# Gate weights of two sequences as 48 rows of one operand, with one 128-wide product per expert, and the step orders rewritten

## The chip, the cores and the metric

The kernel runs on one core of one Trainium2 chip. The metric is device time of one execution in microseconds (us); a median over runs stands beside the time of the one execution that was profiled.

## What is computed

32 sequences of 512 token ids are looked up in a table of 32,000 rows (columns 192 to 255 of it, so 64 features a token). Two blocks follow, each on a layer norm of its input and each added back to it: a gated linear recurrence along the sequence with a 64x64 state, and a block of its own with causal attention and a mixture of eight experts, of which every token uses two. The part that the change touches is this one:

```python
probs = jax.nn.softmax(flat @ router_w.T, axis=-1)
tp, ti = jax.lax.top_k(probs, TOPK)
tp = tp / (jnp.sum(tp, axis=-1, keepdims=True) + 1e-09)
weights = jnp.sum(tp[..., None] * jax.nn.one_hot(ti, NE, dtype=flat.dtype), axis=1)
out = jnp.zeros_like(flat)
for e in range(NE):
    hh = jax.nn.silu(flat @ w1[e].T) * (flat @ w3[e].T)
    out = out + weights[:, e:e + 1] * (hh @ w2[e].T)
```

## The kernel before

The sequences are worked on in 16 pairs. With the features on the partitions, both sequences of a pair fill 128 partitions (64 and 64), and 512 tokens are the columns. Each engine runs a program of its own, and semaphores join them.

The work on a pair is cut into steps with a letter for the stage and a number: g (gates of the recurrence), m (its chunked matrix work), q (projections of the attention), b (attention), a (what follows it), e (router), h (first up product), x (gate weights spread over the features), c (up products of the experts), d (down products). `SKEW` says by how many iterations a stage trails: an iteration works on stage g of one pair, m and q of the pair before it, b and a of still earlier ones, and x, c, d of the pair four behind g. There are iterations 0 to 20; 0 to 5 and 16 to 20 are written out, 6 to 15 are a loop. m runs in iterations 2 to 17, c in iterations 5 to 20.

The order of the work is written by hand: `ORDER` is the order of the steps on TensorE (and on SyncE), `READ_ACT`, `READ_DVE` and `READ_POOL` are those on ScalarE, VectorE and GpSimd. An engine goes through its list strictly, and waits at a step for the semaphores that the step needs.

Steps that a reader and the prediction meet:

- e3 brings the gate weights (three bf16 pieces for each of eight experts) to the partitions of a PSUM bank; ScalarE copies them to `wT` (L822). Steps x0 to x7 on TensorE multiply them by the constant `sele`, so that each expert's weight of a token stands on all 64 features; VectorE reads that as `xg` (L1165).
- h0 and c0 to c11: TensorE multiplies `xh` by w1 (`xh,w`), ScalarE takes Silu into `sl` (L832; the table load for h0's Silu stands right ahead of it), TensorE multiplies `xg` by w3 (`xg,w`), VectorE multiplies the two into `hh` (L1172). Steps d multiply `hh` by w2 (`hh,w`).
- m0 and m1 transpose `kT` and `uT`; ScalarE copies them out as `ktok` and `utok` (L739). At m2 TensorE makes the products of m2 and m3 (`qT,kT`), at m4 those of m4 and m5 (`ktok,utok`), each pair into two PSUM banks in turn: `TWIN`. VectorE reads m2 and m3 as `atm` (L954) and m4 and m5 as `dlt` (L961). m6, m18 and m19 (L971) carry the state along, and m7 and m8 transpose it.
- b23 to b30 are the exponentials, b31 is the last product of attention; ScalarE copies its result to `yT` (L801). a32 and a33 transpose that (`ident,yT`), VectorE divides (`x`, L1073), and a34 transposes on (`ident,x`). b38 on ScalarE copies `qp` (L768). q1 to q3 are `hnT,wq` and `hnT,wk`.

A step that needs a PSUM bank for a short time is a tenant. A small picker goes through the tenants in the order of `ORDER` and gives each the bank that is free and was given out longest ago; where two were given out at one step, the lower number wins:

```python
for step in TENANTS:
    at = ORDER.index({"m3": "m2", "m5": "m4"}.get(step, step))
    free = [bank for bank in range(8) if not taken(bank, at)]
    BANK[step] = min(free, key=used.get)
    used[BANK[step]] = 100 + at
```

`before()` makes TensorE wait, ahead of a tenant's first product, until the bank's previous tenant has been read; `READ` says which semaphore and which count that is (`m2=[("atm", 1)]`, `m3=[("atm", 2)]`, `m5=[("dlt", 2)]`, `m0=[("ktok", 1)]`). For the second step of a twin this wait stands ahead of the first product into the second bank: at m4 that is the third of seven products.

Of the kernel before, what the change touches and what calls it, by code (L numbers as in the profile page):

```python
# [15 lines left out]
NH, NKV, HD = 4, 2, 16  # L16
NE, HID = 8, 170
# [7 lines left out]
PIECES = 3  # L25

def tower(nc, a):
    f32, bf16, i32 = mybir.dt.float32, mybir.dt.bfloat16, mybir.dt.int32
    ACT, AX = mybir.ActivationFunctionType, mybir.AxisListType.X  # L30
    pe, act, dve, pool, sp = nc.tensor, nc.scalar, nc.vector, nc.gpsimd, nc.sync
    ctx = ExitStack()

    def sb(name, shape, dt=f32):
        return ctx.enter_context(nc.sbuf_tensor(name, shape, dt))
# [4 lines left out]
    with ctx:  # L40
# [24 lines left out]
        w1 = sb("w1", [P, NCH, P])  # L65
        w3 = sb("w3", [P, NCH, P])
        w2 = sb("w2", [P, NCH, D])
        sele = sb("sele", [P, NE * D], bf16)
        idx = sb("idx", [P, NP * G], i32)
        idxc = sb("idxc", [P, G], i32)  # L70

# [65 lines left out]
        lg = sb("lg", [P, 15, G, NE])  # L137
        ls = sb("ls", [P, 12, G])
        wp = sb("wp", [P, G, PIECES, NE], bf16)
        wT = sb("wT", [P, 2, T], bf16)  # L140
        sl = sb("sl", [P, 2, 2, T])
        moT = sl[:, 0, 0, :]
        xsq = ab[:, 0, :].rearrange("p (g d) -> p g d", d=D)
# [6 lines left out]

        maskf = mn[:, 1, 0:2 * P]
        self32 = ab[:, 0, 0:NE * D]

        psum = ctx.enter_context(nc.psum_tensor("psum", [P, 8, T], f32))
        banks = [psum[:, i, :] for i in range(8)]
# [14 lines left out]

        ORDER = ("x0 x1 b38 a32 m0 g1 a33 b39 m1 b5 c0 m2 m3 c1 b40 m4 g2 c2 x2 x3 m5 d1 d2 m6 x4 g3 m18 x5 m19 d3 "
# [15 lines left out]
        MAXIMA = [(f"b{6 + 8 * b + 2 * t + x}", b, t, h, m) for b in range(2) for t in range(NT) for x in range(2)  # L190
# [236 lines left out]
        def _(_e):  # L427
            def mm(out, lhsT, rhs, start=True, stop=True, **k):
                return pe.matmul(out, lhsT, rhs, start=start, stop=stop, **k)  # L429
# [8 lines left out]
            def done(step, last):  # L438
                last.then_inc(s[PE_OF[step[0]]], 1)
# [32 lines left out]
            def program(it, stages):  # L472
                for step in [x for x in ORDER if x[0] in stages]:
# [108 lines left out]
                    if c == "b" and 23 <= k <= 30:  # L582
                        if k == 23:
                            pe.wait_ge(s["m_in"], upto("m_in", n, 16))
                            for name, value in behind(step, (0, 1, 5), it, stages):
                                pe.wait_ge(s[name], value)
                        if k == 24:
                            for name, value in before(step, 7, it, stages):
                                pe.wait_ge(s[name], value)
                        for u, (_, b, t, h, m) in [x for x in enumerate(EXPS) if x[1][0] == step]:  # L590
                            if u >= 3:
                                pe.wait_ge(s["pexp"], upto("pexp", n, u - 2))
                            w = T - t * P
                            both = min(m, 2)
                            for x in range(0, m, both):
                                mm(ering[u % 3][:, x * w:(x + both) * w], ks[:, b * NKV + (h + x) // 2, t * P:(t + 1) * P],
                                   qs[:, b * NH + h + x:b * NH + h + x + both, t * P:T], start=x == 0, stop=False,
                                   skip_group_check=True)
# [80 lines left out]
        def _(_e):  # L679
            act.wait_ge(loaded, 16 * LOADS)  # L680

            def program(it, stages):
                for step in [x for x in READ_ACT if x[0] in stages]:
# [611 lines left out]
def _host(x):  # L1295
# [10 lines left out]
    h = {}  # L1306
# [56 lines left out]
    for p in range(PIECES):
        for e in range(NE):
            z[p * NE + e, e, :] = 1.0
    h["sele"] = np.reshape(z, (P, NE * D))
# [18 lines left out]
```

## Time and profile before

| | |
|---|---|
| median of 3 runs | 1499.84 us (1498.64 to 1500.05) |
| the profiled execution | 1499.77 us |
| its span, first to last instruction | 1498.0 us |
| TensorE busy | 1324.9 us, 88% of the span |
| VectorE busy | 1101.6 us, 74% |
| ScalarE busy | 762.4 us, 51% |
| GpSimd busy | 653.0 us, 44% |
| mean granted TensorE clock | 0.955 |

The span is shorter than the execution's own time by 1.77 us, which lie outside the first and the last instruction. Busy shares are means over start-up, loop and tail, so they are read by stretch. In the names PE is TensorE, PEld its weight loads, DVE VectorE, ACT ScalarE, POOL GpSimd and SP SyncE.

### The profile page before, as it was taken

How to read it: one execution, taken by the hardware profiler on the slowest of the kernel's cores; microseconds unless marked ns; L12 is line 12 of the kernel's file. 1: busy time of each engine (PE TensorE's matmuls, PEld its weight loads, DVE VectorE, ACT ScalarE, POOL GpSimd, SP SyncE). 2: the span in 40 equal slices, each digit the busy share in tenths (PEclk: the TensorE clock that was granted, in tenths of full speed). 3: DMA queues.
4: the chain of work that ended last, by engine and by line, in shares of the span. 5: the costliest groups of instructions: out<-in, count | busy, mean ns of one | idle time of the engine just before them, and what ended most of it. 6: DMA issues, size and time to landing. Idle time of an engine off the chain costs nothing.

```text
span 1498.0 us, 25657 instructions
## 1 busy us (share of the span) xinstructions
PE 1324.9 (88%) x8082; PEld 597.3 (40%) x8144; DVE 1101.6 (74%) x2348; ACT 762.4 (51%) x1191; POOL 653.0 (44%) x1245
## 2 busy tenths in 40 slices
PE   0355777999999999999999999999999999999988
PEld 0233343444444444435344444444443534333322
DVE  2426667887888888787888888888878887848444
ACT  0333445556464737465655646483746564453532
POOL 4457374636445463536363644536353433321000
PEclk9855788999999999999999999999999999999989
DMA  4012030302011020302030201102020202020000
GB/s 125 7 8 51 6 55 2 56 2 59 6 39 23 19 44 8 54 8 54 7 55 1 57 6 32 29 19 44 8 54 8 49 3 55 3 55 4 6 8 7
DMA packets 39908, 42.58 MB, mean 28 GB/s; under 512 B 23040, under 2 KB 33664, under 8 KB 38272
## 3 DMA queue, kind: packets, MB, share of 16 engines
q1 hardware_dynamic: 35760, 37.71, 10.8%
q0 software_dynamic: 4096, 4.20, 3.6%
q8 instruction: 29, 0.48, 0.1%
q14 instruction: 23, 0.19, 0.1%
HBM read 27.87 MB, written 14.02 MB: 28 GB/s over the span
## 4 chain that ended last, share of the span: by engine, by line
PE 61%; DVE 20%; issue 8%; ACT 5%; POOL 3%; DMA 1%; SPq 1%; DVEq 1%; ACTq 0%; POOLq 0%
PE psum L429 57%; DVE hh L1172 4%; DVE nm L1047 3%; PE psum L435 3%; ACT pr L796 2%; DVE xg L1165 1%; PE psum L523 1%; DVE mt L988 1%; DVE st L887 1%; DVE uT L940 1%; DVE st L889 1%; SPq L382 1%; DVE mt L1003 1%; DVE mt L1012 1%; ACT sl L832 1%
## 5 line engine op out<-in xcount | busy, mean ns | idle before, releaser
L1172 DVE TENSOR_TENSOR hh<-psum,sl 128x1024 f32<-128x1024 f32 x192 | 234.4, 1221 | 118.3 <-ACT sl L832 57.5
L832 ACT ACTIVATE sl<-psum 128x1024 f32<-128x1024 f32 x192 | 196.2, 1022 | 210.6 <-PE psum L429 196.7
L1047 DVE TENSOR_REDUCE nm<-psum 128x1 f32<-128x384 f32 (+3 forms) x352 | 210.6, 636 | 41.8 <-PE psum L429 41.5
L429 PE MATMUL psum<-xh,w 64*128 64x512 f32 x768 | 218.4, 642 | 7.5 <-DVE x L1073 4.8
L429 PE MATMUL psum<-xg,w 64*64 64x512 f32 (+1 forms) x1024 | 207.5, 618 | 4.9 <-DVE hh L1172 3.3
L796 ACT ACTIVATE pr<-psum 128x512 f32<-128x512 f32 (+1 forms) x352 | 172.4, 565 | 52.4 <-PE psum L429 51.2
L429 PE MATMUL psum<-hh,w 128*64 128x512 f32 x768 | 189.8, 601 | 0.0
L429 PE MATMUL psum<-maskb,identb 128*128 128x128 bf16 (+2 forms) x704 | 174.4, 248 | 8.8 <-issue 4.7
L1213 POOL DMA_INDIRECT x<-in_table,idxc x128 | 122.8, 959 | 41.7 <-issue 39.6
L429 PE MATMUL psum<-qs,ks 128*128 128x512 bf16 (+2 forms) x354 | 108.3, 356 | 19.0 <-DMA qs<-mscr 7.5
L429 PE MATMUL psum<-ks,qs 128*128 128x128 bf16 (+3 forms) x480 | 109.9, 302 | 11.6 <-DVE nm L1047 8.7
L429 PE MATMUL psum<-xT,proj 128*128 128x512 f32 x192 | 112.6, 675 | 6.4 <-ACT xT L695 2.3
L429 PEld LDWEIGHTS psum<-xg,w 64*64 64x64 f32 (+1 forms) x1024 | 58.4, 160 | 118.7 <-issue 75.8
L357 POOL TENSOR_TENSOR mt<-mt 128x8 f32<-128x8 f32 (+1 forms) x96 | 19.8, 207 | 187.7 <-DVE mt L346 182.7
L1165 DVE TENSOR_TENSOR xg<-psum,xh 128x512 f32<-128x512 f32 x128 | 83.4, 683 | 24.7 <-PE psum L429 24.3
L429 PEld LDWEIGHTS psum<-ks,qs 128*128 128x128 bf16 x512 | 44.9, 101 | 136.3 <-DVE nm L1047 91.9
L429 PE MATMUL psum<-pr,va 128*32 128x512 f32 (+3 forms) x1024 | 97.2, 452 | 0.2 <-ACT pr L796 0.2
L1221 POOL TENSOR_TENSOR ek<-eexp,kT 128x512 f32<-128x512 f32 x16 | 20.3, 1269 | 157.9 <-ACT eexp L730 157.9
L429 PEld LDWEIGHTS psum<-xh,w 64*128 64x128 f32 x768 | 60.2, 187 | 62.9 <-issue 45.0
L429 PEld LDWEIGHTS psum<-qs,ks 128*128 128x128 bf16 x384 | 35.3, 99 | 112.9 <-ACT pr L796 54.8
L429 PEld LDWEIGHTS psum<-hh,w 128*64 128x64 f32 x768 | 48.2, 136 | 78.2 <-issue 65.3
L429 PEld LDWEIGHTS psum<-maskb,identb 128*128 128x128 bf16 x704 | 70.3, 100 | 19.9 <-issue 18.0
(224 smaller groups left out, 2286.1 us busy)
## 6 DMA issues: line engine op xcount, KB each, us to landing
qs<-qscr SPq DMA_DIRECT2D x32, 256.0 KB
qscr<-qp SPq DMA_DIRECT2D x16, 384.0 KB, 2.5
qs<-qscr SPq DMA_DIRECT2D x32, 128.0 KB
out<-ot SPq DMA_DIRECT2D x32, 128.0 KB, 2.0
kscr<-kp SPq DMA_DIRECT2D x16, 192.0 KB, 2.7
ks<-kscr SPq DMA_DIRECT2D x16, 192.0 KB
x<-in_table,idxc POOLq DMA_INDIRECT x128
ks<-kscr SPq DMA_DIRECT2D x16, 128.0 KB
```

The costliest lines, as they stand in the source:

```text
L357: pool.tensor_tensor(out=tiny[2], in0=tiny[4], in1=tiny[4], op=ALU.mult).then_inc(s[name], 1)
L382: sp.dma_start(dst if type(dst) is bass.AP else dst[(slice(None),) * len(dst.shape)], a[name]).then_inc(loaded, 16)
L429: return pe.matmul(out, lhsT, rhs, start=start, stop=stop, **k)
L435: last = pe.transpose(misc[:, t * P:(t + 1) * P], src(t), ident[:, :])
L523: last = pe.transpose(misc[:, (j - lo) * P:(j - lo + 1) * P], dlt[:, j, :], ident[:, :])
L796: act.activation(pr[:, q % 2, h:h + m, 0:w], ering[u % 3][:, 0:m * w].rearrange("p (h w) -> p h w", w=w), ACT.Exp).then_inc(s["pexp"], 1)
L832: act.activation(sl[:, u % 2, :, :], h1pair, ACT.Silu).then_inc(s["silu"], 1)
L1047: dve.tensor_reduce(out=nm[:, t, b * NH + h:b * NH + h + m], in_=sring[u % 2][:, 0:m * w].rearrange("p (h w) -> p h w", w=w), axis=AX, op= ...
L1165: tt(out=xg[:, k % RING, :], in0=misc[:, :], in1=xh[:, :], op=ALU.mult).then_inc(s["xg"], 1)
L1172: tt(out=hh[:, k % 3, :, :], in0=h3pair, in1=sl[:, k % 2, :, :], op=ALU.mult).then_inc(s["hh"], 1)
L1213: pool.indirect_dma_start(out=x0[:, g, :], out_offset=None, in_=a["table"], in_offset=bass.IndirectOffsetOnAxis(ap=idxc[:, g:g + 1], axis= ...
L1221: tt(out=ek[:, :], in0=eexp[:, :], in1=kT[:, :], op=ALU.mult).then_inc(s["ek"], 1)
```

## The change

Three parts.

1. The gate weights. Before, e3 made eight transposes into 24 rows by 1024 columns of bf16, and ScalarE copied them to `wT` with the two sequences side by side in the columns. Each step x was two products 64 wide, one for each sequence. After, e3 makes four products with the identity, each for both sequences, into 48 rows by 512 columns; ScalarE copies 48 rows by 512 columns; and each step x is one product 128 wide against a `sele` whose 48 rows hold both sequences. `sele` and the float32 input that it is cast from double in size (from 512 to 1024 columns).
2. `ORDER`, `READ_ACT`, `READ_DVE` and `READ_POOL` are all rewritten. Since the picker goes by `ORDER`, the banks change too.
3. A local name, `both`, becomes `wide`.

```diff
-        sele = sb("sele", [P, NE * D], bf16)
+        sele = sb("sele", [P, NE * P], bf16)
...
-        wT = sb("wT", [P, 2, T], bf16)
+        wT = sb("wT", [P, T], bf16)
...
-        ORDER = ("x0 x1 b38 a32 m0 g1 a33 b39 m1 b5 c0 m2 m3 c1 b40 m4 g2 c2 x2 x3 m5 d1 d2 m6 x4 g3 m18 x5 m19 d3 "
+        ORDER = ("x0 b38 b39 m0 x1 m1 x2 a32 b5 g1 a33 c0 m2 b40 c1 m3 m4 c2 m5 m6 x3 b41 a34 d1 g2 g3 d2 c3 x4 "
...
-        READ_DVE = ("g1 x0 x1 a32 a33 c0 m2 g2 c1 m3 m4 m5 x2 c2 x3 x4 x5 c3 m6 m18 m19 c4 a35 c5 b6 x6 b8 b9 b10 b11 "
+        READ_DVE = ("g1 x0 x1 a32 a33 x2 g2 c0 m2 c1 m3 m4 c2 m5 x3 c3 x4 a35 m6 c4 m18 a37 x5 x6 m19 b6 b8 b9 b10 "
...
                     if c == "x":
 
                         pe.wait_ge(s["wT"], upto("wT", n))
-                        for b in range(2):
-                            last = mm(misc[D * b:D * b + D, :], sele[:, k * D:(k + 1) * D], wT[:, b, :])
-                        done(step, last)
+                        done(step, mm(misc[:, :], sele[:, k * P:(k + 1) * P], wT[:, :]))
                     if step == "e3":
                         pe.wait_ge(s["wp"], full("wp", n))
-                        for g in range(G):
-                            col = (g % 2) * T + (g // 2) * P
-                            last = pe.transpose(misc[:, :].bitcast(bf16)[0:PIECES * NE, col:col + P],
-                                                wp[:, g, :, :].rearrange("p a b -> p (a b)"), identb[:, :])
+                        for t in range(NT):
+                            last = mm(misc[0:2 * PIECES * NE, t * P:(t + 1) * P],
+                                      wp[:, 2 * t:2 * t + 2, :, :].rearrange("p b a e -> p (b a e)"), identb[:, :])
                         done(step, last)
...
-                        act.activation(wT[0:PIECES * NE, :, :].rearrange("p b t -> p (b t)"),
-                                       misc[:, :].bitcast(bf16)[0:PIECES * NE, :], ACT.Copy).then_inc(s["wT"], 1)
+                        act.activation(wT[0:2 * PIECES * NE, :], misc[0:2 * PIECES * NE, :], ACT.Copy).then_inc(s["wT"], 1)
...
-    z = np.zeros((P, NE, D), np.float32)
+    z = np.zeros((P, NE, 2, D), np.float32)
```

With the new lists the picker gives m2 bank 6, m3 bank 0, m4 bank 1, m5 bank 0 and a34 bank 0 again; before, it gave them banks 1, 6, 0, 1 and 1. a33 goes to bank 1, which m0 had (before: bank 6).

The next rows are the order of TensorE's instructions, in the loop, from m4 to the steps behind c2. `ktok,utok` is m4 with m5, `xh,w` and `xg,w` are c2, `wT,sele` is x2 or x3, `ident,x` is a34. Before:

```order
L429 MATMUL psum<-ktok,utok 128x128 [waits utok,ktok,va]
L429 MATMUL psum<-ktok,utok 128x128
L429 MATMUL psum<-ktok,utok 128x128 [waits atm]
L429 MATMUL psum<-ktok,utok 128x128 x4
L429 MATMUL psum<-xh,w 128x512 [waits silu]
L429 MATMUL psum<-xh,w 128x512
L429 MATMUL psum<-xg,w 128x512 [waits hh]
L429 MATMUL psum<-xg,w 128x512
L429 MATMUL psum<-wT,sele 64x512 [waits wT,atm]
L429 MATMUL psum<-wT,sele 64x512
L429 MATMUL psum<-wT,sele 64x512 [waits wT,dlt]
```

After:

```order
L429 MATMUL psum<-ktok,utok 128x128 [waits utok,ktok,yn]
L429 MATMUL psum<-ktok,utok 128x128
L429 MATMUL psum<-ktok,utok 128x128 [waits atm]
L429 MATMUL psum<-ktok,utok 128x128 x4
L429 MATMUL psum<-xh,w 128x512 [waits silu]
L429 MATMUL psum<-xh,w 128x512
L429 MATMUL psum<-xg,w 128x512 [waits hh]
L429 MATMUL psum<-xg,w 128x512
L429 MATMUL psum<-wT,sele 128x512 [waits wT,atm]
L435 MATMUL psum<-ident,x 128x128 [waits yn,dlt]
L435 MATMUL psum<-ident,x 128x128 x3
L429 MATMUL psum<-hh,w 64x512 [waits hh]
```

The third `ktok,utok` waits for `atm` in both: before for the read of m2 (count 1, the bank's last tenant), after for the read of m3 (count 2). Step x is one product instead of two, and a34 stands right behind x3, where its bank was m5's and it waits for `dlt`.

The order on VectorE at the same place, from the read of m2 (`atm`) or the step ahead of c1 on; `hh` is the read of a step c, `atm` that of m3, the two `dlt` those of m4 and m5. Before:

```order
L1172 TENSOR_TENSOR hh<-psum,sl 128x1024
L953 REGISTER_ALU
L954 TENSOR_TENSOR atm<-psum,chunkmask 128x512
L960 REGISTER_ALU
L961 TENSOR_TENSOR dlt<-psum,batchmask 128x4x128
L960 REGISTER_ALU
L961 TENSOR_TENSOR dlt<-psum,batchmask 128x3x128
L1164 REGISTER_ALU
L1165 TENSOR_TENSOR xg<-psum,xh 128x512
```

After:

```order
L950 TENSOR_TENSOR atm<-psum,chunkmask 128x512
L1164 REGISTER_ALU
L1168 TENSOR_TENSOR hh<-psum,sl 128x1024
L949 REGISTER_ALU
L950 TENSOR_TENSOR atm<-psum,chunkmask 128x512
L956 REGISTER_ALU
L957 TENSOR_TENSOR dlt<-psum,batchmask 128x4x128
L1164 REGISTER_ALU
L1168 TENSOR_TENSOR hh<-psum,sl 128x1024
L956 REGISTER_ALU
L957 TENSOR_TENSOR dlt<-psum,batchmask 128x3x128
```

m3's read stands behind c1's `hh` in both; m5's read moved from ahead of c2's `hh` to behind it.

The order on ScalarE at the end of an iteration; `pr` is the last exponential, `yT` the read of b31, `sl` that of h0. Before:

```order
L796 ACTIVATE pr<-psum 128x4x128 [waits pe_st]
L831 ISA [waits pe_moe]
L832 ACT_TABLE_LOAD
L832 ACTIVATE sl<-psum 128x1024 [waits pe_h1]
L800 REGISTER_ALU
L801 ACTIVATE yT<-psum 128x512 [waits pe_pv]
```

After:

```order
L793 ACTIVATE pr<-psum 128x4x128 [waits pe_st]
L818 REGISTER_ALU
L819 ACTIVATE wT<-psum 48x512 [waits pe_prep]
L797 REGISTER_ALU
L798 ACTIVATE yT<-psum 128x512 [waits pe_pv]
L827 ISA [waits pe_moe]
L828 ACT_TABLE_LOAD
L828 ACTIVATE sl<-psum 128x1024 [waits pe_h1]
```

`yT` moved ahead of the table load and h0's Silu. In both, b38's `qp` and m0's `ktok` follow at the start of the next iteration. On TensorE q1 and q2 also moved: they stood behind g15 and b27, and stand ahead of g14 and g15 now.

## Rows read from the trace of the kernel before

**Rows 1.** The page: busy time by engine, with shares of the span.

```profile
PE 1324.9 (88%) x8082; PEld 597.3 (40%) x8144; DVE 1101.6 (74%) x2348; ACT 762.4 (51%) x1191; POOL 653.0 (44%) x1245
```

**Rows 2.** The chain that ended last in order of time: start, length, what.

```profile
435.71 13.36 PE psum L429 x89
...
517.09 13.36 PE psum L429 x88
```

**Rows 3.** Busy time per engine in three stretches, then granted clock, DMA share, GB/s.

```profile
431.60:513.00 81.40, 79.58 (x511) 36.29 (x511) 67.81 (x147) 46.80 (x75) 40.07 (x78) 1.00 0.16 29
...
1329.00:1332.30 3.30, 3.30 (x13) 0.80 (x12) 0.17 (x2) 1.92 (x3) 2.42 (x3) 0.50 0.00 0
15.00:20.00 5.00, 0.00 (x0) 0.00 (x0) 0.00 (x0) 0.00 (x0) 0.00 (x0) 1.00 0.88 337
```

**Rows 4.** TensorE's timeline at the start of iteration 7: start, length, operation, [idle before].

```profile
431.62 0.62 PE L429 MATMUL psum<-wT,sele 128*64 128x512 bf16 x4
...
435.71 1.13 PE L429 MATMUL psum<-xh,w 64*128 64x512 f32 x4 [0.48 <-DVE x L1073]
...
439.65 1.03 PE L429 MATMUL psum<-xg,w 64*128 64x512 f32 x4
440.50 0.94 PE L429 MATMUL psum<-ktok,utok 64*128 64x128 f32 x13
...
443.37 0.62 PE L429 MATMUL psum<-wT,sele 128*64 128x512 bf16 x4
443.82 1.88 PE L429 MATMUL psum<-hh,w 128*64 128x512 f32 x8
```

**Rows 5.** VectorE's timeline in the same stretch.

```profile
441.03 1.23 DVE L1172 TENSOR_TENSOR hh<-psum,sl 128x1024 f32<-128x1024 f32 x1
442.17 0.68 DVE L954 TENSOR_TENSOR atm<-psum,chunkmask 128x512 f32<-128x512 f32 x1
442.76 1.15 DVE L961 TENSOR_TENSOR dlt<-psum,batchmask 128x512 f32<-128x512 f32 x2
...
450.34 2.28 DVE L971 SCALAR_TENSOR_TENSOR dlt<-dlt,wexp 128x128 f32<-128x128 f32 x6
```

**Rows 6.** TensorE's timeline further on, where its product is what VectorE waits for.

```profile
489.54 1.13 PE L429 MATMUL psum<-xg,w 64*128 64x512 f32 x4
```

**Rows 7.** VectorE's timeline there, and at the end of the iteration.

```profile
490.77 1.23 DVE L1172 TENSOR_TENSOR hh<-psum,sl 128x1024 f32<-128x1024 f32 x1 [0.59 <-PE psum L429]
...
504.82 0.69 DVE L1037 TENSOR_TENSOR t<-psum,ropeq 128x512 f32<-128x512 f32 x1 [2.18 <-PE psum L429]
```

**Rows 8.** ScalarE's timeline from the end of iteration 6 into iteration 7.

```profile
430.31 1.28 ACT L832 ACT_TABLE_LOAD   x1
431.60 1.02 ACT L832 ACTIVATE sl<-psum 128x1024 f32<-128x1024 f32 x1
432.52 0.59 ACT L801 ACTIVATE yT<-psum 128x512 f32<-128x512 f32 x1
...
433.52 0.60 ACT L739 ACTIVATE ktok<-psum 128x512 f32<-128x512 f32 x1
```

**Rows 9.** Groups of instructions by form: busy, mean ns, idle before.

```profile
L429 PE MATMUL psum<-qs,ks 128*128 128x512 bf16 x162 | 58.8, 397 | 13.9 <-DMA qs<-mscr 7.5 <-ACT pr L796 5.0
...
L429 PE MATMUL psum<-wT,sele 128*64 128x512 bf16 x256 | 42.6, 392 | 0.0
```

**Rows 10.** TensorE's timeline in iteration 2, the pipeline still filling.

```profile
86.98 2.08 PE L429 MATMUL psum<-xT,proj 128*128 128x512 f32 x2 [0.27 <-ACT mt L752]
89.83 3.25 PE L429 MATMUL psum<-qT,stT 128*128 128x64 f32 x14 [0.78 <-ACT mn L709]
```

**Rows 11.** TensorE's timeline at the starts of iterations 18 and 19.

```profile
1327.60 0.63 PE L435 MATMUL psum<-ident,yT 128*128 128x128 f32 x4 [1.55 <-ACT yT L801]
...
1328.99 2.08 PE L429 MATMUL psum<-xh,w 64*128 64x512 f32 x4
...
1400.30 0.63 PE L435 MATMUL psum<-ident,yT 128*128 128x128 f32 x4 [1.54 <-ACT yT L801]
```

More of the change, by code:

```diff
@@ L152, in tower @@
         maskf = mn[:, 1, 0:2 * P]
-        self32 = ab[:, 0, 0:NE * D]
+        self32 = ab[:, 0:2, :].rearrange("p a t -> p (a t)")
         psum = ctx.enter_context(nc.psum_tensor("psum", [P, 8, T], f32))
@@ L170, in tower @@
         SKEW = dict(f=0, g=1, m=2, q=2, b=3, a=4, e=4, h=4, x=5, c=5, d=5)
-        ORDER = ("x0 x1 b38 a32 m0 g1 a33 b39 m1 b5 c0 m2 m3 c1 b40 m4 g2 c2 x2 x3 m5 d1 d2 m6 x4 g3 m18 x5 m19 d3 "
[3 rows of a table removed]
-            "e11 g14 g15 e12 b27 q1 q2 g16 q3 b28 e3 b29 b30 e4 h0 b31 q4 m17").split()
-        READ_ACT = ("b38 m0 m1 b39 b5 b40 c0 g1 c1 b41 c2 c3 g4 a34 c4 g7 m7 m8 m11 c5 g8 a36 c6 m10 m12 g9 c7 g5 g18 "
-            "c8 c9 g17 e0 b22 m15 c10 g10 e1 e7 g19 c22 b23 b24 g12 q0 b25 b26 g14 b27 b28 e3 b29 b30 h0 b31").split()
-        READ_DVE = ("g1 x0 x1 a32 a33 c0 m2 g2 c1 m3 m4 m5 x2 c2 x3 x4 x5 c3 m6 m18 m19 c4 a35 c5 b6 x6 b8 b9 b10 b11 "
-            "a37 b12 m9 c6 m12 b13 m13 b14 b16 b17 c7 b18 x7 m14 b19 c8 b20 b21 b43 m15 c9 g6 m16 c10 e2 c11 "
-            "e8 m17 g11 g13 e11 c23 q1 g15 e12 g16 e4 q2 q3").split()
-        READ_POOL = ("b38 b39 b40 b41 g2 g3 m5 f0 b42 a37 a38 m13 m14 m16 g15 g16 q2 m17 q4").split()
+        ORDER = ("x0 b38 b39 m0 x1 m1 x2 a32 b5 g1 a33 c0 m2 b40 c1 m3 m4 c2 m5 m6 x3 b41 a34 d1 g2 g3 d2 c3 x4 "
[3 rows of a table added]
+            "m16 g14 e11 g15 b27 g16 e12 q3 b28 e3 q4 m17 e4 b29 b30 h0 b31").split()
+        READ_ACT = ("b38 m0 m1 b39 g1 b5 c0 b40 b41 c1 c2 a34 c3 g4 c4 a36 g7 c5 m7 m8 m11 m10 m12 c6 g8 c7 g9 g5 g18 "
+            "c8 c9 m15 e0 b22 g17 c10 g10 g19 e1 e7 c22 b23 b24 g12 b25 q0 b26 g14 b27 b28 b29 b30 e3 b31 h0").split()
+        READ_DVE = ("g1 x0 x1 a32 a33 x2 g2 c0 m2 c1 m3 m4 c2 m5 x3 c3 x4 a35 m6 c4 m18 a37 x5 x6 m19 b6 b8 b9 b10 "
+            "b11 c5 m9 m12 b12 m13 c6 x7 b13 b14 b16 b17 m14 b18 c7 b19 b20 c8 b21 m15 b43 c9 m16 c10 g6 e2 "
+            "c11 m17 e8 g11 g13 e11 c23 q1 g15 e12 g16 e4 q2 q3").split()
+        READ_POOL = ("b38 b39 b40 b41 g2 g3 m5 a37 b42 f0 m13 m14 a38 m16 g15 g16 q2 m17 q4").split()
         MAXIMA = [(f"b{6 + 8 * b + 2 * t + x}", b, t, h, m) for b in range(2) for t in range(NT) for x in range(2)
@@ L593, in program @@
                             w = T - t * P
[L594 to L597, printed above, removed]
+                            wide = min(m, 2)
+                            for x in range(0, m, wide):
+                                mm(ering[u % 3][:, x * w:(x + wide) * w], ks[:, b * NKV + (h + x) // 2, t * P:(t + 1) * P],
+                                   qs[:, b * NH + h + x:b * NH + h + x + wide, t * P:T], start=x == 0, stop=False,
                                    skip_group_check=True)
@@ L1186, in _ @@
             presets = 0
-            for ap, v in ((qs[96:P, :, :], 0.0), (ks[96:P, :, :], 0.0), (va[:, :, :, :], 0.0), (wT[:, :, :], 0.0),
+            for ap, v in ((qs[96:P, :, :], 0.0), (ks[96:P, :, :], 0.0), (va[:, :, :, :], 0.0), (wT[:, :], 0.0),
                           (wdec[:, :], 1.0), (mext[:, 0:1], 0.0), (half3[:, :], 1.5),
@@ L1361, in _host @@
     h["w2"] = z
-    z = np.zeros((P, NE, D), np.float32)
[L1363 to L1366, printed above, removed]
+    z = np.zeros((P, NE, 2, D), np.float32)
+    for b in range(2):
+        for p in range(PIECES):
+            for e in range(NE):
+                z[(b * PIECES + p) * NE + e, e, b, :] = 1.0
+    h["sele"] = np.reshape(z, (P, NE * P))
     h["idx"] = np.reshape(np.transpose(np.reshape(x["x"], (NP, 2, NT, P)), (3, 0, 2, 1)), (P, NP * G))
```

6 rows, old and new, of the table ORDER are left out of this document.

## The prediction, made before the changed kernel ran

> **What bounds the kernel now.** I read the page first, then the chain that ended last, then the steady iterations by stretch, and last the timelines around the steps that move. The page has TensorE at 1324.9 us, 88% of the span, VectorE next at 74% [rows 1]; a mean over start-up, loop and tail, so the loop has to be read by itself. The chain shows the same stretch of TensorE coming back every 81.38 us (517.09 − 435.71) [rows 2]: the period of an iteration. In one such iteration TensorE is busy for 79.58 of 81.40 us at a granted clock of 1.00, VectorE for 67.81 and ScalarE for 46.80 [rows 3]. So in the loop TensorE sets the time. Work taken off another engine gives nothing there, and each us in which TensorE must wait is a us of the iteration. At most 1.8 us an iteration of idling is left to win back; what can be lost has no such bound.
>
 A bf16 product 128 wide over 512 columns is in the trace as `qs,ks`, at 397 ns [rows 9], the same as one half. So the single product takes about the time of the pair: 0.2 to 0.25 us for 0.23. Eight steps give −0.2 to +0.2, and I take nothing. e3 halves its products, some 0.2 us; two more changes between tile shapes in an iteration, each no longer than one such product, take that back. ScalarE's copy for `wT` halves its columns; nobody waits for it on TensorE's side. Sum of the gate weights: 0 an iteration. The doubled `sele` brings 256 KB more at start-up; the DMA engines move 337 GB/s there [rows 3], so 0.8 us once, or nothing if it hides behind the other loads. I take 0.8.
>
> **The moved steps** are then all that matters, and I go through the waits that they make on TensorE.
>
> *m4's third product.* It is the first into m5's bank, which now is m3's, so it waits for m3's read; before it was m2's, read long before, and the thirteen `ktok,utok` follow `xg,w` without idle (439.65 to 440.50) [rows 4]. VectorE reads m3 only behind c1's `hh`, and that can't begin before TensorE ends c1. From the rows: `hh` starts 0.10 us after TensorE's `xg,w` ends (490.77 − 490.67) [rows 6, 7]; it takes 1.14 (441.03 to 442.17), and `atm` 0.60 (442.17 to 442.76) [rows 5]; I put 0.15 for the way back to TensorE, an estimate from the 0.10. TensorE has two of the seven products to do meanwhile, 2/7 of some 0.9 = 0.25. So 0.10 + 1.14 + 0.60 + 0.15 − 0.25 = **1.75 us**. Bounds 1.5 to 1.9.
>
> *a34.* It takes m5's bank and so waits for m5's read, which now stands behind c2's `hh`. From c2's end: 0.10 + 1.14 + 0.55 (the rest of the 1.15 for both `dlt` [rows 5]) + 0.15 − 0.23 for x3 = **1.7 us**. Bounds 1.4 to 1.9. The stall at m4 doesn't help, since c2's `hh` can't start before c2 ends on TensorE. Queued behind a34 stand d1, d2 and c3.
>
> *c0.* Before, it waits 0.48 us for VectorE's division [rows 4]. That VectorE is late there goes back to q1, for whose product it idles 2.18 us [rows 7]; q1 and q2 now come earlier, so I let this wait go. In its place comes ScalarE. b31 ended at 431.27 + 0.43, 0.08 us into iteration 7; the table load ran ahead of that (430.31 to 431.59) and `ktok` was done at 434.12, 2.5 us into the iteration [rows 8]. With `yT` ahead of the load, ScalarE does from 0.13 us into the iteration: `yT` and `qp` 1.00 (432.52 to 433.52), the load 1.29, Silu 0.92 (431.60 to 432.52), `ktok` 0.60 [rows 8]: done at 3.94. a33 now takes m0's bank and waits for that `ktok`; with 0.15 for the way and half a us for a33, c0 starts at 4.6 us instead of 4.09 (435.71 − 431.62) [rows 4]. **+0.5 us**; bounds −0.4 (no wait at all) to +0.8.
>
> *m7* needs m19's result. VectorE now does from c3's end on TensorE: two `hh` (2.28), a35 and three `xg` (five times 0.60), three pairs of `dlt` (2.28 by the six at 450.34), and a37, one operation of 512 columns and four short ones, for which I take 1.2, an estimate: 8.8 [rows 5], 9.0 with the ways. TensorE has c4, c5 and d3, five pairs of products at 0.85 (439.65 to 440.50) to 1.06 [rows 4], some 4.8, and shorter steps for which I take 3.6, an estimate: 8.4. **+0.6 us**; bounds 0 to 1.2.
>
> *Short ones.* c1, c7, m8, b22 and g15 each get a wait that I put between 0 and 0.3 us, since VectorE's or ScalarE's read of a bank comes right behind the step ahead; two waits of 0.26 and 0.16 or so go from b17 and c11. **+0.55**; bounds −0.4 to +1.
>
> Sum 1.75 + 1.7 + 0.5 + 0.6 + 0.55 = 5.1 us an iteration (bounds 2.1 to 6.8). Iterations 5 to 17 hold both m and c: 13 times 5.1 = 66.3 us.
>
> **The ends.** In iteration 2, at a clock of half, g8 stands at 86.98 ahead of m9 at 89.83 [rows 10]; now m9 comes first, and the chain that fills the pipeline moves up by at most 2.85 us. I take −2.5, bounds −5 (again in the next iteration) to 0. In iterations 18 and 19 TensorE waits 1.55 and 1.54 us for `yT`, which ScalarE copies behind the table load [rows 11]; `yT` is ahead of the load now, −3, bounds −5 to −1.
>
> **The sum.** The profiled execution took 1499.77 us (span 1498.0 and 1.77 outside it), the median of the runs 1499.84, the same. 1499.8 + 66.3 + 0.8 − 2.5 − 3 = 1561.4; I say 1562.
>
> **Table loads.** By the rows a load costs ScalarE its 1.28 us and nothing more: it begins at 430.31 and Silu at 431.60 [rows 8]. The Trainium skill, "ScalarE: Activation LUTs", section *What ACT_TABLE_LOAD costs*, has a drain of about 1.38 us beside the load of 1.28, some 2.66 us a switch; the trace shows no such gap behind the load. Were it so, its place on c0's path would count twice (the fourth rival).
>
> **The rivals.**
> 1. *The clock falls at the new waits.* After the 1.55 us wait at 1327.60 the granted clock is 0.50, 1.2 of 2.4 GHz, for 3.3 us [rows 3], and `xh,w` x4 takes 2.08 us at 1328.99 instead of 1.13 [rows 4, 11]; after the 1.54 at 1400.30 nothing of the kind is in the record. Now there are two longer waits in every iteration, some 2.6 us apart. A spell costs half of 3.3 = 1.65 us; one in every iteration gives 13 times that, 21 us: 1583; two, 1604. For it: the length of the waits. Against it: TensorE works without a break between them.
> 2. *Only part of the stalls is there.* If VectorE's read of m5 at a34 or the chain through c0 and m7 has more slack than I give it, the sum is between 2.1 and 4 an iteration: 1522 to 1547.
> 3. *Not slower.* The order names `atm` at m4's third product before and after alike, and before nothing waits there. If what it waits for is done in time now too (m3's read ahead of c1's end, so that VectorE hides it), the same holds for a34, and what is left is the wait at c0 (0.48) and the short ones at b17 and c11, which go: −0.9 an iteration, 1499.8 − 12 − 5 = 1483. It is decided by whether m3's read falls before or behind c1's `hh` on VectorE; the order of after says behind.
> 4. *A table load that costs as much again:* 13 times 1.29 = 17 us on c0's path, 1578.
> 5. *The change does nothing:* all waits are in time already hidden elsewhere: 1500.
>
> **How the numbers follow.** Chances: the forecast (1548 to 1578) 0.58; clock (1578 to 1604) 0.17; part of the stalls (1510 to 1548) 0.13; the load twice 0.04; not slower 0.05; no change 0.03. The range reaches down to 1538, taking in the upper part of the second rival, and up to 1598, short of two spells in each iteration; left out are the lower part of the second (0.08), the third and fifth (0.08) and the top of the first (0.04). Changes under 0.2%, 3 us, can't be told from none here. Slower 0.92, the same 0.03, faster 0.05.
>
> **What would show it.** In the profile after: the chain's period should be about 86.5 us; TensorE should have an idle of 1.7 us within `ktok,utok`, released by VectorE's `atm`, and one ahead of `ident,x`, released by `dlt`; `ident,yT` (a33) should wait for ScalarE's `ktok`, and `ident,dlt` (m7) for VectorE; `wT,sele` should be eight products of some 0.23 us an iteration. In iterations 18 and 19 the waits for `yT` should be gone. If the first two idles are missing, the forecast is wrong; if they are there and the period is near 88, the granted clock will show why.

## The result, and the profile after

The changed kernel takes 1570.37 us, median of 4 runs (1567.89 to 1575.91), against 1499.24 us before: a ratio of 1.0493, with a 95% interval of 1.0467 to 1.0519. I said 1562, and 1538 to 1598. The profiled execution took 1568.66 us, 68.9 more than that of before.

The page's engine line after, with busy time and share of the span of 1566.8 us, answers to [rows 1]:

```profile
PE 1336.8 (85%) x7857; PEld 599.9 (38%) x7952; DVE 1121.2 (72%) x2348; ACT 759.6 (48%) x1191; POOL 653.0 (42%) x1245
```

The chain that ended last repeats every 557.53 − 470.35 = 87.18 us, where [rows 2] have 81.38:

```profile
470.35 6.32 PE psum L429 x54
...
557.53 6.32 PE psum L429 x54
```

So a steady iteration is 5.80 us longer. Where they went is read from TensorE's waits in one iteration, 438.9 to 526.1 (engine, line, releaser: us in all, times, longest):

```profile
PE psum L435 <- DVE dlt L957: 1.9, 1, 1.9
PE psum L429 <- DVE atm L950: 1.6, 1, 1.6
PE psum L435 <- ACT ktok L736: 1.2, 1, 1.2
...
PE psum L523 <- DVE dlt L967: 0.3, 1, 0.3
```

The first three are a34, m4's third product and a33; the last is m7. Before, the only wait above 0.3 us in an iteration was that of [rows 4] for VectorE's division; it isn't in the list any more. TensorE's timeline at the same place as [rows 4] has each wait with what stands ahead of it:

```profile
442.84 0.66 PE L435 MATMUL psum<-ident,yT 128*128 128x128 f32 x4 [1.16 <-ACT ktok L736]
...
447.53 1.13 PE L429 MATMUL psum<-xg,w 64*128 64x512 f32 x4
448.49 0.60 PE L429 MATMUL psum<-ktok,utok 64*128 64x128 f32 x4
450.66 0.82 PE L429 MATMUL psum<-ktok,utok 64*128 64x128 f32 x9 [1.56 <-DVE atm L950]
...
455.16 0.66 PE L435 MATMUL psum<-ident,x 128*128 128x128 f32 x4 [1.85 <-DVE dlt L957]
```

Four of the `ktok,utok` records are done, then TensorE stands still until VectorE's second `atm`. VectorE's timeline, against [rows 5], shows why: each `hh` starts about 0.1 us after TensorE's last `xg,w`, and the read that TensorE waits for stands behind it.

```profile
448.78 1.22 DVE L1168 TENSOR_TENSOR hh<-psum,sl 128x1024 f32<-128x1024 f32 x1 [0.70 <-PE psum L429]
449.92 0.68 DVE L950 TENSOR_TENSOR atm<-psum,chunkmask 128x512 f32<-128x512 f32 x1
...
453.41 1.23 DVE L1168 TENSOR_TENSOR hh<-psum,sl 128x1024 f32<-128x1024 f32 x1 [1.30 <-PE psum L429]
454.55 0.55 DVE L957 TENSOR_TENSOR dlt<-psum,batchmask 128x384 f32<-128x384 f32 x1
```

`atm` ends at 450.60 and TensorE goes on at 450.66; `dlt` ends at 455.10, `ident,x` starts at 455.16. ScalarE's timeline, against [rows 8]:

```profile
438.85 0.60 ACT L798 ACTIVATE yT<-psum 128x512 f32<-128x512 f32 x1 [0.94 <-PE psum L429]
439.46 1.28 ACT L828 ACT_TABLE_LOAD   x1
440.76 1.02 ACT L828 ACTIVATE sl<-psum 128x1024 f32<-128x1024 f32 x1
441.68 0.62 ACT L765 ACTIVATE qp<-t 128x512 bf16<-128x512 f32 x1
442.20 0.59 ACT L736 ACTIVATE ktok<-psum 128x512 f32<-128x512 f32 x1
```

`ktok` ends at 442.79 and a33 starts at 442.84. The load is followed by Silu after 1.30 us (before: 1.29). The windows have the steady iteration, and the two places in iterations 5 to 17 where the granted clock fell to 0.50 (columns as in [rows 3]):

```profile
438.90:526.10 87.20, 80.67 (x491) 36.30 (x497) 69.15 (x147) 46.65 (x75) 40.15 (x78) 1.00 0.15 27
...
1057.70:1061.10 3.40, 1.84 (x13) 1.11 (x12) 2.42 (x4) 1.02 (x1) 2.85 (x10) 1.00 0.52 158
1061.10:1064.50 3.40, 3.40 (x17) 2.69 (x16) 0.69 (x1) 0.43 (x1) 1.95 (x6) 0.51 0.70 132
1235.20:1238.60 3.40, 1.85 (x12) 1.02 (x12) 2.52 (x4) 1.02 (x1) 2.93 (x9) 1.00 0.46 146
1238.60:1242.00 3.40, 3.40 (x17) 2.88 (x18) 0.69 (x1) 0.18 (x1) 2.07 (x7) 0.50 0.58 124
```

Both times the stretch ahead of the fall has TensorE busy for 1.84 or 1.85 of 3.40 us: it spans the waits at m4 and a34. In the eleven other iterations the same waits pass without a fall. The busy time does not tell them apart: from 975.80 to 979.20 TensorE is busy for 1.55 us only, and the clock stays at 1.00 behind it.

By stretches of the profiled execution: iteration 5 starts at 264.40 us after and at 268.68 before (−4.3); iterations 5 to 17 take 1135.6 and 1056.2 (+79.4: 13 times 5.80 is 75.4; the two slow stretches give 3.4; iteration 14, which alone has a wait of 1.2 us for VectorE's `nm`, some 1.6; and iteration 17 takes back about 1); from iteration 18 on 166.8 and 173.1 (−6.3). That is the 68.8 of the spans.

### The profile page after: what moved, and what is told of

It is laid out like the page before. It is cut to its first block, busy times and chain, and to the rows that moved or that the text cites. A ratio compares the mean times of both kernels' runs of the same rounds, so it can differ in the third digit from the quotient of the medians.

```text
span 1566.8 us, 25263 instructions
## 1 busy us (share of the span) xinstructions
PE 1336.8 (85%) x7857; PEld 599.9 (38%) x7952; DVE 1121.2 (72%) x2348; ACT 759.6 (48%) x1191; POOL 653.0 (42%) x1245
## 4 chain that ended last, share of the span: by engine, by line
PE 64%; DVE 13%; issue 9%; ACT 6%; POOL 4%; DMA 1%; SPq 1%; DVEq 0%; ACTq 0%; another core or an unknown queue 0%; POOLq 0%
PE psum L429 59%; PE psum L435 3%; DVE hh L1168 2%; ACT pr L793 2%; POOL x L1209 1%; DVE nm L1043 1%; PE psum L523 1%; DVE dlt L967 1%; DVE xg L1161 1%; ACT sl L828 1%; DVE atm L950 1%; DVE mt L984 1%; ACT atm L752 1%; ACT ht L745 1%; SPq L382 1%
## 5 line engine op out<-in xcount | busy, mean ns | idle before, releaser
L429 PE MATMUL psum<-xg,w 64*64 64x512 f32 (+1 forms) x1024 | 211.3, 616 | 5.1 <-DVE hh L1168 4.4
L429 PEld LDWEIGHTS psum<-xg,w 64*64 64x64 f32 (+1 forms) x1024 | 62.9, 159 | 119.4 <-issue 62.3
L357 POOL TENSOR_TENSOR bt<-bt 128x8 f32<-128x8 f32 x48 | 10.4, 217 | 210.8 <-DVE bt L346 208.3
L429 PEld LDWEIGHTS psum<-hh,w 128*64 128x64 f32 x768 | 44.7, 135 | 90.3 <-issue 83.1
```

Of the source, the lines that this page charges most:

```text
L357: pool.tensor_tensor(out=tiny[2], in0=tiny[4], in1=tiny[4], op=ALU.mult).then_inc(s[name], 1)
```

## The experiments

**The two halves of the change, each alone.** The first kernel has the gate weights with the four orders of before (the line shown is the first of one); the second has the new orders with `sele`, `wT` and the steps x and e3 of before (the step x is shown). Both diffs go from the changed kernel.

```diff
-        ORDER = ("x0 b38 b39 m0 x1 m1 x2 a32 b5 g1 a33 c0 m2 b40 c1 m3 m4 c2 m5 m6 x3 b41 a34 d1 g2 g3 d2 c3 x4 "
...
+        ORDER = ("x0 x1 b38 a32 m0 g1 a33 b39 m1 b5 c0 m2 m3 c1 b40 m4 g2 c2 x2 x3 m5 d1 d2 m6 x4 g3 m18 x5 m19 d3 "
```

> The gate weights on 48 rows and the 128-wide products, with the orders of the kernel before. Theory (the loss is three waits that the new orders make; a 128-wide product takes the time of the pair of 64-wide ones): no change, 1497 to 1503 us. Rival (the products and the changes of tile shape between them cost something, at least 1 us an iteration): 1513 us or more. Second rival (the halved products save 1 us an iteration): 1487 us or less.

It took 1507.57 us against 1499.51: 1.0058 (1.0037 to 1.0078). That is between the two expectations and fits neither. Its period is 81.79 us, 0.41 above that of before. TensorE's rows between c2 and c3 in iteration 8, those of the gate weights alone first:

```profile
526.87 0.60 PE L429 MATMUL psum<-wT,sele 128*128 128x512 bf16 x2
527.40 1.94 PE L429 MATMUL psum<-hh,w 128*64 128x512 f32 x8
529.27 0.60 PE L429 MATMUL psum<-wT,sele 128*128 128x512 bf16 x2
529.81 1.08 PE L429 MATMUL psum<-hh,w 128*64 128x512 f32 x4
```

and those of before:

```profile
524.74 0.62 PE L429 MATMUL psum<-wT,sele 128*64 128x512 bf16 x4
525.19 1.88 PE L429 MATMUL psum<-hh,w 128*64 128x512 f32 x8
526.91 0.60 PE L429 MATMUL psum<-wT,sele 128*64 128x512 bf16 x4
527.34 1.02 PE L429 MATMUL psum<-hh,w 128*64 128x512 f32 x4
```

From the first product of x2 to the first of d1 there are 0.53 us, before 0.45; from x4's to d3's 0.54, before 0.43; the eight products of d1 and d2 take 1.87 until x4, before 1.72. Before, `wT,sele` and `hh,w` had one tile shape, 128*64; now a step x between two steps d is a change of shape on both sides.

```diff
-                        done(step, mm(misc[:, :], sele[:, k * P:(k + 1) * P], wT[:, :]))
+                        for b in range(2):
+                            last = mm(misc[D * b:D * b + D, :], sele[:, k * D:(k + 1) * D], wT[:, b, :])
+                        done(step, last)
```

> The new orders, with the gate weights as before. Theory: as slow as the changed kernel, 1565 to 1575 us, and the same three waits in every iteration. Rival (part of the loss belongs to the gate weights): below 1558 us.

1572.24 us, 1.0483 (1.046 to 1.0506): as expected, the whole loss comes with the orders, and the three waits are there. Its period is 87.46. With these orders most steps x stand beside steps of shape 128*128, and there the pairs are the ones that pay. x1, the transposes behind it and x2, with the pairs of before:

```profile
703.62 0.41 PE L429 MATMUL psum<-wT,sele 128*64 128x512 bf16 x2
703.96 0.66 PE L435 MATMUL psum<-ident,uT 128*128 128x128 f32 x4
704.55 0.41 PE L429 MATMUL psum<-wT,sele 128*64 128x512 bf16 x2
```

and in the changed kernel:

```profile
439.38 0.38 PE L429 MATMUL psum<-wT,sele 128*128 128x512 bf16 x1
439.59 0.60 PE L435 MATMUL psum<-ident,uT 128*128 128x128 f32 x4
440.03 0.38 PE L429 MATMUL psum<-wT,sele 128*128 128x512 bf16 x1
```

From x1 to x2 there are 0.93 us with the pairs and 0.65 with the single product. But x0 to x2 stand ahead of a33, and what they save there TensorE waits longer for `ktok`: 0.45 us with the pairs, 1.16 in the changed kernel. In all, 87.46 − 87.18 = 0.28 us reach the period. In both comparisons 0.20 us come from e3 (from its first product to the next step 0.54 us with eight products, 0.34 with four). All parts together, the gate weights are worth −0.3 us of the period with the new orders, and +0.4 with the old ones, where steps x stand between steps d.

**The waits, one by one.** One step moved on VectorE, then two:

```diff
-        READ_DVE = ("g1 x0 x1 a32 a33 x2 g2 c0 m2 c1 m3 m4 c2 m5 x3 c3 x4 a35 m6 c4 m18 a37 x5 x6 m19 b6 b8 b9 b10 "
+        READ_DVE = ("g1 x0 x1 a32 a33 x2 g2 c0 m2 m3 c1 m4 c2 m5 x3 c3 x4 a35 m6 c4 m18 a37 x5 x6 m19 b6 b8 b9 b10 "
```

> The changed kernel with one step moved in VectorE's order: the read of m3 ahead of c1's. Theory: the idle ahead of m4's third product goes, 2.0 us in each of 13 iterations, 26 us: about 1544 us, and the wait ahead of a34 stays at 1.8 to 1.9 us. Rival (the waits share a cause, VectorE's lateness, so that what one gives the next takes): a34's wait grows by as much, 1565 to 1572 us.

1541.99 us. The period falls from 87.18 to 85.26, by 1.92 us. From the first `ktok,utok` to c2's first product there are 0.89 us (531.33 to 532.22) and not 2.72 (448.49 to 451.21). Of the waits of an iteration the one for `atm` is gone, and a34's has not grown:

```profile
PE psum L435 <- DVE dlt L957: 1.5, 1, 1.5
PE psum L435 <- ACT ktok L736: 1.2, 1, 1.2
```

It has not shrunk either. The trace of the changed kernel has no record of x3's product ahead of a34, so that the 1.85 us there contain it; here it is on record:

```profile
534.15 0.39 PE L429 MATMUL psum<-wT,sele 128*128 128x512 bf16 x1
536.07 0.66 PE L435 MATMUL psum<-ident,x 128*128 128x128 f32 x4 [1.53 <-DVE dlt L957]
```

```diff
-        READ_DVE = ("g1 x0 x1 a32 a33 x2 g2 c0 m2 m3 c1 m4 c2 m5 x3 c3 x4 a35 m6 c4 m18 a37 x5 x6 m19 b6 b8 b9 b10 "
+        READ_DVE = ("g1 x0 x1 a32 a33 x2 g2 c0 m2 m3 c1 m4 m5 c2 x3 c3 x4 a35 m6 c4 m18 a37 x5 x6 m19 b6 b8 b9 b10 "
```

> The changed kernel with two steps moved in VectorE's order: the read of m3 ahead of c1's and that of m5 ahead of c2's. Theory: both idles go, 2.0 and 1.7 us in 13 iterations, and with them the stretches at half clock: 1517 to 1522 us. Rival (the waits go on to c3 or m7, since VectorE does the same work): 1545 us or more.

1516.71 us, period 83.50, another 1.76. In the profiled execution no stretch at half clock is left in iterations 5 to 17; there was none in that of the run with m3 alone either. The longest waits left in an iteration:

```profile
PE psum L435 <- ACT ktok L736: 1.2, 1, 1.2
PE psum L523 <- DVE dlt L967: 0.3, 1, 0.3
```

**The bank.** The orders untouched, one tie of the picker broken the other way:

```diff
-            BANK[step] = min(free, key=used.get)
+            BANK[step] = min(free, key=lambda b: (used[b], -b if step == "m5" else b))
```

> The changed kernel with all its orders, and one tie of the bank picker broken the other way: m5 gets m2's bank instead of m3's (and with it x3, a34 and some later steps get other banks). Theory (the two idles come from the shared bank): both go without a step moved, as with the two reads moved, about 1517 us (1512 to 1522). Rival (VectorE's order as such holds TensorE up, by other waits): 1545 us or more.

1519.5 us, 1.014 (1.0123 to 1.0157), period 83.39. The 1.6 and 1.9 us for `atm` and `dlt` are gone. The 0.2 us at the second place is the time of x3's product, of which this trace has no record:

```profile
PE psum L435 <- ACT ktok L736: 1.2, 1, 1.2
...
PE psum L435 <- DVE dlt L957: 0.2, 1, 0.2
```

So neither VectorE's order alone nor the shared bank alone makes these two waits; they come from the two together.

**The table load.** From the kernel with both reads moved:

```diff
-            "c8 c9 m15 e0 b22 g17 c10 g10 g19 e1 e7 c22 b23 b24 g12 b25 q0 b26 g14 b27 b28 b29 b30 e3 b31 h0").split()
+            "c8 c9 m15 e0 b22 g17 c10 g10 g19 e1 e7 c22 b23 b24 g12 b25 q0 b26 g14 b27 b28 b29 b30 e3 h0 b31").split()
```

> The kernel with the reads of m3 and m5 moved (1516.7 us), and besides on ScalarE h0's table load and Silu ahead of yT again, as before the change. Theory: a33 no longer waits 1.2 us for ktok, c0 starts 0.6 to 0.7 us earlier, 8 us in all: about 1508 us. Rival 1 (the wait goes on to c0 itself, which then waits for VectorE's division): 1515 to 1518 us. Rival 2 (a load costs ScalarE about 1.4 us more than it shows, and all of it was on the path): about 1500 us.

The period falls from 83.50 to 82.80 as the theory has it: the wait for `ktok` is gone, and one of 0.4 for `yT` is there.

```profile
PE psum L435 <- ACT yT L798: 0.4, 1, 0.4
```

But the median is 1515.67 us (1514.43 to 1522.86), 1.0 below that of the run without this step. In the profiled executions iterations 5 to 17 gain 8.1 us, and start-up loses 2.1 and the tail 3.5 (167.2 to 170.7). The gain of the loop was of the expected size. What the ends lose is not shown to belong to the step. At start-up the loss is there before a moved step runs: in iteration 1 a pair of projections takes 1.13 us in the run without this step and 2.08 here, as long as at half clock in [rows 10], and iteration 2 begins 3.5 us later (58.75 against 55.26).

```profile
50.52 1.13 PE L429 MATMUL psum<-xT,proj 128*128 128x512 f32 x2 [0.78 <-ACT mn L706]
50.77 2.08 PE L429 MATMUL psum<-xT,proj 128*128 128x512 f32 x2 [0.78 <-ACT mn L706]
```

In the tail, a stretch at 0.50 of 3.4 us from 1345.4 on, which the other run hasn't, costs half of that, 1.7 of the 3.5. Whether other executions of this kernel have the same, no trace shows; their times spread from 1514.43 to 1522.86, so that a gain of some us can be lost in them.

**q1 and q2 alone, in the kernel before.** What the diff shows is the end of `ORDER`:

```diff
-            "e11 g14 g15 e12 b27 q1 q2 g16 q3 b28 e3 b29 b30 e4 h0 b31 q4 m17").split()
+            "e11 q1 g14 q2 g15 e12 b27 g16 q3 b28 e3 b29 b30 e4 h0 b31 q4 m17").split()
```

> The kernel before with one thing moved on TensorE: q1 and q2 ahead of g14 and g15 instead of behind b27. Theory: VectorE is no longer late for a32's division, the wait of 0.5 us ahead of c0 goes, in 13 iterations some 6 us: about 1493 us. Rival (ScalarE's ktok or the exponentials hold c0 or b27 instead): 1497 to 1502 us.

The wait ahead of c0 goes: the list of an iteration has only these two left.

```profile
PE psum L429 <- issue: 0.3, 2, 0.2
PE psum L429 <- ACT pr L796: 0.3, 1, 0.3
```

Yet the time is 1499.58 us, 0.9996 (0.9984 to 1.0009). The period falls by 0.18 us only, 81.38 to 81.20: c0 starts 0.46 earlier, and q2's and q3's steps take 0.2 and 0.1 longer at their new places. Iteration 5 starts 2.9 us later, at 271.62, and here too the time is lost ahead of the moved steps: the same projections take 2.08 us, and iteration 2 begins at 58.98 instead of 54.97. The expectation of 1493 was wrong: it counted the wait alone, and neither the longer steps q2 and q3 nor such a start.

**Neighbours of the same shape.** From the kernel of the gate weights alone, with q1 and q2 moved as above:

```diff
-        ORDER = ("x0 x1 b38 a32 m0 g1 a33 b39 m1 b5 c0 m2 m3 c1 b40 m4 g2 c2 x2 x3 m5 d1 d2 m6 x4 g3 m18 x5 m19 d3 "
-            "c3 g4 a34 c4 a35 g7 m7 c5 b41 m8 b6 b7 b8 x6 d4 b9 m11 b10 g8 b11 c6 b12 m9 d5 b13 m10 m12 b42 "
+        ORDER = ("x0 x1 b38 a32 m0 g1 a33 b39 m1 b5 c0 m2 m3 c1 b40 m4 g2 c2 x2 x3 m5 d1 d2 m6 g3 m18 m19 d3 "
+            "c3 x4 g4 a34 c4 x5 a35 g7 m7 c5 b41 m8 b6 b7 b8 x6 d4 b9 m11 b10 g8 b11 c6 b12 m9 d5 b13 m10 m12 b42 "
...
-            "e11 g14 g15 e12 b27 q1 q2 g16 q3 b28 e3 b29 b30 e4 h0 b31 q4 m17").split()
+            "e11 q1 g14 q2 g15 e12 b27 g16 q3 b28 e3 b29 b30 e4 h0 b31 q4 m17").split()
...
-        READ_DVE = ("g1 x0 x1 a32 a33 c0 m2 g2 c1 m3 m4 m5 x2 c2 x3 x4 x5 c3 m6 m18 m19 c4 a35 c5 b6 x6 b8 b9 b10 b11 "
+        READ_DVE = ("g1 x0 x1 a32 a33 c0 m2 g2 c1 m3 m4 m5 x2 c2 x3 c3 x4 m6 m18 m19 c4 x5 a35 c5 b6 x6 b8 b9 b10 b11 "
```

> The kernel of the gate weights with the orders of before (1507.6 us), with q1 and q2 moved ahead and x4 and x5 moved from between the steps d to steps whose products are 128 by 128 as well (x4 behind c3, x5 behind c4). Theory: what the gate weights cost there is the change of tile shape on both sides of a step x between two steps d; x4 and x5 give 0.2 to 0.3 us an iteration and q1 0.5: about 1498 us (1495 to 1501). Rival (a 128-wide product costs more wherever it stands): 1501 to 1504 us.

1511.9 us (1508.05 to 1515.38), slower than its start, and neither expectation holds. The steps moved behave as the theory says: d2, g4, x5 and a35 together take 0.32 us less of TensorE, and c0 starts 0.46 earlier. But m7 got x5's bank and waits for its read, which VectorE reaches only behind the state steps and c4:

```profile
PE psum L523 <- DVE xg L1161: 0.8, 1, 0.8
```

Of the shape itself this shows the direction; as a time it settles nothing.

**All small waits at once.** From the changed kernel, its TensorE order kept:

```diff
-        READ_ACT = ("b38 m0 m1 b39 g1 b5 c0 b40 b41 c1 c2 a34 c3 g4 c4 a36 g7 c5 m7 m8 m11 m10 m12 c6 g8 c7 g9 g5 g18 "
+        READ_ACT = ("m0 m1 b38 b39 g1 b5 c0 b40 b41 c1 c2 a34 c3 g4 c4 a36 g7 c5 m7 m8 m11 m10 m12 c6 g8 c7 g9 g5 g18 "
...
-        READ_DVE = ("g1 x0 x1 a32 a33 x2 g2 c0 m2 c1 m3 m4 c2 m5 x3 c3 x4 a35 m6 c4 m18 a37 x5 x6 m19 b6 b8 b9 b10 "
-            "b11 c5 m9 m12 b12 m13 c6 x7 b13 b14 b16 b17 m14 b18 c7 b19 b20 c8 b21 m15 b43 c9 m16 c10 g6 e2 "
+        READ_DVE = ("g1 x0 x1 a32 a33 x2 c0 m2 m3 c1 m4 m5 g2 c2 x3 c3 x4 a35 m6 c4 m18 x5 x6 m19 a37 b6 b8 b9 b10 "
+            "b11 c5 m9 m12 b12 c6 m13 x7 b13 b14 b16 b17 m14 b18 c7 b19 b20 c8 b21 m15 b43 c9 m16 c10 g6 e2 "
```

> The changed kernel with its TensorE order as it is and seven steps moved on the readers: m3 ahead of c1 and m5 ahead of c2 (as in the run of 1516.7 us), and besides on ScalarE ktok and utok ahead of qp (yT stays ahead of the load), on VectorE a37 behind m19, c6 ahead of m13, and g2 behind m5. Theory (each remaining wait is one late read): of the waits left ktok's falls by 0.5 us, m7's 0.3, c7's 0.45 and c1's 0.2 go: 83.5 to about 82.1 us an iteration, and the gains at start-up and in the tail stay: 1497 us (1493 to 1502). Rival (other waits come in their place, as after q1 was moved in the kernel before): 1508 us or more.

1535.33 us, 1.0247 (1.0229 to 1.0265): the rival. m7's wait is gone and `ktok`'s halved, but there are other late reads that TensorE now waits for: on VectorE one `xg` stands behind g2, one behind m13, and `nm` behind a37:

```profile
PE psum L429 <- DVE xg L1161: 1.0, 2, 0.6
PE psum L429 <- DVE nm L1043: 0.9, 1, 0.9
PE psum L435 <- ACT ktok L736: 0.6, 1, 0.6
```

The period is 83.89, no better than 83.50, and iteration 5 starts at 275.2 us, 12 later than in the run that moved m3 and m5 alone. Of these, 3.3 are there when iteration 2 begins (58.58 against 55.26), with the same slow projections; which of the four moves makes the rest was not separated.

**The tail, in the kernel before.**

```diff
-                for step in [x for x in READ_ACT if x[0] in stages]:
+                order = READ_ACT[:-2] + ["b31", "h0"] if type(it) is int and it >= NP else READ_ACT
+                for step in [x for x in order if x[0] in stages]:
```

> The kernel before with one thing moved in the iterations after the loop alone (16 to 20): on ScalarE yT ahead of h0's table load and Silu. Theory (the 6 us that the changed kernel gains in the tail come for the larger part from this step): the waits of 1.1 to 1.5 us for yT at the starts of iterations 17 to 19 go, and with the one of iteration 18 the half clock behind it: 3.5 to 5 us less, about 1495 us. Rival (the gain comes from other steps, or Silu's lateness takes it back): 1498 to 1501 us.

1497.94 us, 0.9989 (0.9975 to 1.0004): inconclusive by the median. The profile says more. The waits for `yT`, 4.2 us in iterations 17 to 19, are gone, and in their place TensorE waits for Silu and `ktok`:

```profile
PE psum L429 <- ACT sl L833: 3.7, 4, 1.6
...
PE psum L429 <- ACT ktok L740: 1.4, 1, 1.4
```

Iteration 17 takes 79.71 us as before, 18 takes 70.68 instead of 72.71, 19 takes 51.65 instead of 51.74, and the rest 1.6 us less; from iteration 18 on that is 169.4 instead of 173.1. What iteration 18 gains is close to the 1.7 us of the half clock behind its wait, which doesn't come here. In the last one TensorE is busy at 0.50 for 4.01 us (1441.6 to 1448.4) instead of 7.30 (1445.0 to 1455.2); half of the difference is 1.6. So the waits only changed their names, and by this estimate the clock made nearly all of the difference, in an execution that was one of the faster of its kernel (1495.84 us of 1493.35 to 1502.5).

## Why the prediction was right, and where it was not

**TensorE sets the loop's time, and waits are added whole: right.** The period grew by what TensorE waits longer.

**The products cost nothing: wrong by the neighbours.** I compared one product with a pair and found 0.23 us for both; that holds (0.21 us from x1 to the step behind it), and e3 gave the 0.2 that I took for it. The step that failed is "two more changes between tile shapes", which were to take that back: the number of changes depends on which steps stand beside a step x, so the gate weights give −0.3 us with the new orders and +0.4 with the old. The Trainium skill, "TensorEngine Tiling (Array Packing)", section *Key Properties*, says that a change of tiling mode drains TensorE. The rows of the first two experiments are in keeping with it: there are 0.08 to 0.11 us between the start of an x pair and the d behind it that before were not there, and 0.28 from x1 to x2 that go where the change of shape goes.

**m4's third product and a34: right.** 1.75 and 1.7 predicted; the idles are 1.56 and, with x3's product on record, 1.53, and taking them away gave 1.92 and 1.76 us of the period. The tie experiment shows the cause, a bank shared by m3 and m5. With these two waits there, the second, third and fifth rivals are out.

**c0: right in mechanism, small by a little.** a33 waits for `ktok`, and that is behind the load; predicted +0.5, and moving the load gave 0.70 back. A load costs its 1.3 us and nothing behind it, so the fourth rival is out: with as much again, `ktok` would have ended 1.3 us later than the 442.79 that it did. That q1's move removes the old wait is also as predicted; in the sum it mattered little.

**m7 and the short waits: the kind right, sizes off.** m7's wait is 0.26 us where I took 0.6; c7 alone is 0.48 us longer and c1 0.23. Period less the three large terms, 5.80 − 1.92 − 1.76 − 0.70 = 1.42, is for these together, with the 0.3 that the products save on the other side; I had 1.15.

**The clock: rival 1 came true in part.** Two falls in the loop of the profiled execution, about 1.7 us each (half of 3.4). I had put a chance of 0.17 on it with one fall in every iteration. The slowest run, 1575.91, has a mean granted clock of 0.956 and the profiled one 0.962, so the number of falls is likely what spreads the four runs over 8 us; no trace of the slowest run shows it.

**The ends: too small, and in part for another reason.** For start-up I took −2.5 and +0.8 for the larger `sele`, together −1.7, and −3 for the tail; they are −4.3 and −6.3. The step that I named for start-up is there: in iteration 2 m9 (`qT,stT`) starts 33.0 us into the iteration instead of 34.9. m4 waits longer there (4.83 us instead of 2.53), but the wait for GpSimd's `xc` right behind it falls from 4.77 to 1.79, so that this costs nothing. What failed is that the gain should last: the iteration got no shorter (67.39 us, 66.98 before), since `hnT,wq` now waits 1.42 us for ScalarE and then takes 3.75 us at half clock, where before the clock rose before its end (3.15). The profile of the orders alone has the same waits and 64.82 us there. Iteration 3 gave 5.2 (71.91 instead of 77.15), where TensorE's wait for `xc` fell from 6.3 to 1.7 us; which step of the orders moved that is open. The 0.8 for `sele` no run separates: `xT,proj` starts at 46.61 us after and at 46.00 before, but at 46.00 too in the run with m3 and m5 moved, which has the larger `sele`.

In the tail the waits for `yT` are gone, as I had it, and TensorE waits 0.40 and 1.33 us for Silu in their place. The larger part is the clock, which I left out of this term: from iteration 18 on TensorE is busy at 0.50 for 3.06 us after (from 1518.5), and for 3.40 and 7.30 before (from 1329.0 and 1445.0). Half of the difference, 3.8 of the 6.3 us, is an estimate of what that gives.

That 1562 came so near 1570 is partly luck: iterations 5 to 17 are 13 us longer than I had them, and the ends give back 6 more.

## What to carry to other kernels

Where buffers are handed out by a rule and read in an order written elsewhere, look up for each wait which earlier reader it is really for: the same semaphore name stood there before and after, and only the count had changed. A read that stands on an in-order engine behind a product of the waiting engine is a stall of that read's whole length, however idle the reader is on average. And price a change of a product's shape with its neighbours, not by itself, and by where it stands: what is saved ahead of a wait for another engine is only waited longer.

## What the runs showed of the hardware

The granted clock can fall within a loop that keeps TensorE busy for 92% (80.67 of 87.20 us): twice in thirteen iterations with the same instructions, each time behind a stretch with 1.84 or 1.85 of 3.40 us busy. What sets these two apart is open, as a stretch with 1.55 busy was followed by no fall. And a wait that was cut short often left the time where it was: q1's move took away 0.46 us at one place and gave 0.3 back at others of the same engine.
